# Second attention: at most three maxima in a step, the values one step later, the first keys' projection ahead of the first scores

**Profiler page.** How to read it: one execution, slowest core, us unless ns; L and a number is a source line. 1 busy time by engine, 2 the same in 40 slices (tenths; PEclk the granted TensorE clock), 3 DMA queues, 4 the chain that set the end, 5 groups by cost and what they waited for, 6 DMA issues and landing times. The chain is left out here.

```text
span 1541.4 us, 37800 instructions
## 1 busy us (share of the span) xinstructions
PE 1237.0 (80%) x13724; PEld 810.3 (53%) x13725; DVE 972.8 (63%) x2220; ACT 629.9 (41%) x1023; POOL 433.4 (28%) x373
## 2 busy tenths in 40 slices
PE   3788885379168979999999999999999999944873
PEld 2555563257124646566665655656556555633652
DVE  3445556311567758777787877877778778665333
ACT  2111114134114535555556555555555555631331
POOL 0000003357112422232423324223233242003662
PEclk9999995589558989999999999999999999966997
DMA  4679855865256877878878777787787778121113
GB/s 127 203 247 307 266 178 155 176 155 145 62 140 183 190 192 148 167 160 161 158 154 171 159 156 156 157 164 156 154 163 162 158 154 158 29 62 54 40 38 90
DMA packets 276829, 233.20 MB, mean 151 GB/s; under 512 B 65409, under 2 KB 261769, under 8 KB 276652
## 3 DMA queue, kind: packets, MB, share of 16 engines
q1 hardware_dynamic: 271484, 222.20, 62.8%
q0 software_dynamic: 4480, 8.01, 2.1%
q10 hardware_dynamic: 816, 2.36, 0.4%
HBM read 180.80 MB, written 51.81 MB: 151 GB/s over the span
## 5 line engine op out<-in xcount | busy, mean ns | idle before, releaser
L1458 DVE TENSOR_REDUCE at_mx<-at_psR 112x1 f32<-112x500 f32 x768 | 484.4, 673 | 49.8 <-PE at_psR L1279 49.8
L1379 ACT ACTIVATE at_prob<-at_psS 128x896 f32<-128x896 f32 (+1 forms) x384 | 352.0, 917 | 184.1 <-PE at_psS L1319 180.0
L1279 PE MATMUL at_psR<-all_kst,at_qmx 96*112 96x500 bf16 x768 | 278.1, 406 | 24.8 <-POOL at_qmx L1529 8.6
L1319 PE MATMUL at_psS<-at_qst,all_kst 120*128 120x112 bf16 (+1 forms) x3072 | 217.9, 214 | 8.5 <-DVE at_qst L1473 7.9
L1337 PE MATMUL at_psO<-at_prob,at_val 128*17 128x112 f32 x6144 | 222.8, 263 | 0.6 <-ACT at_prob L1379 0.5
L1319 PEld LDWEIGHTS at_psS<-at_qst,all_kst 120*128 120x128 bf16 (+1 forms) x3072 | 187.4, 102 | 57.6 <-issue 31.2
L1518 POOL TENSOR_TENSOR at_kparts<-at_krest,at_zeros 128x500 bf16<-128x500 f32 x90 | 112.0, 1244 | 334.8 <-DVE at_krest L1451 334.8
L1337 PEld LDWEIGHTS at_psO<-at_prob,at_val 128*17 128x17 f32 x6144 | 124.9, 97 | 122.1 <-issue 101.2
L1395 ACT COPY at_val<-at_psR 128x256 f32<-128x256 f32 (+2 forms) x224 | 73.2, 342 | 229.8 <-PE at_psR L1287 229.8
L1279 PEld LDWEIGHTS at_psR<-all_kst,at_qmx 96*112 96x112 bf16 x768 | 85.4, 130 | 98.5 <-issue 55.2
L1529 POOL TENSOR_TENSOR at_qmx<-at_qraw,at_qmask 96x896 bf16<-96x896 bf16 x32 | 60.0, 1875 | 260.1 <-DMA at_qraw<-q_parts 260.1
(11 more groups left out here) (263 smaller groups left out, 1478.2 us busy)
## 6 DMA issues: line engine op xcount, KB each, us to landing
all_kst<-k_parts SPq DMA_DIRECT2D x96, 375.0 KB, 6.7
k_parts<-at_kparts SPq DMA_DIRECT2D x270, 125.0 KB
va_side<-in_ctx SPq DMA_DIRECT2D x32, 768.0 KB, 7.4
va_ctxT<-in_ctxT SPq DMA_DIRECT2D x16, 1500.0 KB
all_kst<-k_parts SPq DMA_DIRECT2D x96, 250.0 KB, 7.6
at_ctxT<-in_ctxT SPq DMA_DIRECT2D x32, 750.0 KB, 4.8
all_kst<-k_parts SPq DMA_DIRECT2D x96, 125.0 KB, 8.2
ff_w<-in_L_w SPq DMA_DIRECT2D x32, 256.0 KB, 2.8
```

The lines of the kernel that those rows point to most:

```text
L1279: last = nc.tensor.matmul(R[0:PW, 0:KT], qmx[w][:, PW * p:PW * p + PW], kst[w][0:SR, p, KT * i:KT * i + KT], start=True, stop=True)
L1319: last = nc.tensor.matmul(psS[0:n, j % 2, p // 4, PW * (p % 4):PW * (p % 4) + PW], kst[u][:, p, P * j:P * j + n], qst[u][:, PW * p:PW * p ...
L1379: nc.scalar.activation(prob[j % 2][0:n, :].rearrange("p (a q) -> p a q", a=2), psS[0:n, j % 2, :, 0:QW // 2], ACT.Exp).then_inc(s_exp, 1)
L1458: v.reduce_max(mx[:, i, p:p + 1], R[0:PW, 0:KT], axis=AX_X).then_inc(freed, 1)
```

**Timings so far.**

| what | value |
|---|---|
| median of 3 runs | 1537.2 us (1533.19 to 1546.14) |
| the profiled execution | 1543.17 us, span 1541.4 us |
| TensorE matmul, VectorE, ScalarE busy in the span | 1237.0, 972.8, 629.9 us |
| TensorE busy of 280 us, from 540, 820 and 1100 us | 255.79, 263.02, 249.95 us |
| granted TensorE clock in these stretches | 0.98, 1.00, 0.96 |
| idle of TensorE ahead of the scores of step 0 at 1008.39 us, until the query rows were written | 0.24 us |
| start of the product for the rows unit of that body | 1006.91 us |
| two issues of the load of `ctxT`, one element apart | at 1003.60 and 1030.75 us |

**Task.**

```python
q = _split_heads(query_modal @ Wq.T + bq)
k = _split_heads(key_value_modal @ Wk.T + bk)
v = _split_heads(key_value_modal @ Wv.T + bv)
scale = HEAD_DIM ** (-0.5)
scores = jnp.einsum('bhnd,bhmd->bhnm', q, k) * scale
attn = jax.nn.softmax(scores, axis=-1)
x = jnp.einsum('bhnm,bhmd->bhnd', attn, v)
x = x.transpose(0, 2, 1, 3).reshape(query_modal.shape)
return x @ Wo.T + bo
```

**Patch.**

`MAXIMA` says how many products for maxima stand in each of the twelve steps. It goes from up to four in steps 0 to 8 to at most three in steps 0 to 9; they remain 24. `VALUES` is the step of the first of the six values units, which moves from 2 to 3, so that they stand in steps 3 to 8 instead of 2 to 7. The rows unit moves from step 10 to 11. On TensorE, the keys unit of step 0 is formed ahead of that step's scores instead of behind them, and the unit formed between the scores and the product with the values in step 0 is now the first maximum. The order in which the other engines take the units follows the same list.

```diff
@@ -1024,10 +1024,10 @@
     SCALE = float(HD) ** -0.5
     PARTS_Q = (0, 0, 0, 1, 1, 2)
     PW, QW = 2 * T, H * T
-    MAXIMA = (1, 1, 1, 4, 4, 3, 4, 3, 3, 0, 0, 0)
+    MAXIMA = (1, 1, 2, 3, 3, 3, 3, 3, 3, 2, 0, 0)
     BANKS = 3
     PLACE = 3
-    VALUES = 2
+    VALUES = 3
     VW = 2 * HD + 1
     qd = nc.dram_tensor("q_parts", (NPAIR, 6, 2, HD, NT * P), BF16, kind="Internal").ap()
     kd, kst = early.kd, early.kst
@@ -1097,7 +1097,7 @@
                     units[j].insert(PLACE, ("values", j - VALUES))
                 if ends and j == 5:
                     units[j].append(("out", 0))
-                if maxima and j == 10:
+                if maxima and j == 11:
                     units[j].append(("rows", 0))
             return units
 
@@ -1307,6 +1307,9 @@
 
                 for j in range(NCH):
                     g, n = NCH * b + j, min(P, S - P * j)
+                    waiting = list(units[j])
+                    if j == 0 and waiting and waiting[0].kind == "keys":
+                        form(waiting.pop(0))
                     if has(b, 0, B - 1):
                         if isinstance(b, int) and b == 0 and j == 0:
                             pe.wait_ge(s_ones, 32)
@@ -1320,7 +1323,6 @@
                                                     kst[u][:, p, P * j:P * j + n], qst[u][:, PW * p:PW * p + PW],
                                                     start=True, stop=True)
                         last.then_inc(s_S, 1)
-                    waiting = list(units[j])
                     if j < 10 and waiting:
                         form(waiting.pop(0))
                     if (j > 0 and has(b, 0, B - 1)) or (j == 0 and has(b, 1, B)):
```

**Forecast.** The prediction took TensorE to bound the second attention. A context wait of 1.8 us less a gain of 1.2 us, 0.6 us an element times 29, gave 17 us more: 1552 us, between 1528 and 1572.

**Effect.** The edit cost 5.1% of the run time.

| what | before | after |
|---|---|---|
| median | 1539.31 us | 1618.46 us (1612.47 to 1630.9, 6 runs) |
| ratio to before | 1 | 1.0508, 95% interval 1.0468 to 1.0548 |
| span of the profiled execution | 1541.4 us | 1629.1 us |
| from one load of `ctxT` to the next, near 1000 us | 27.5 us | 30.9 us |

The change makes the kernel slower by 5.1%, about 78 us. The distance of the loads is a mean, from 1003.60 to 1086.23 us over three elements before and from 969.90 to 1124.23 us over five after. It grew by 3.3 us in this stretch. The median before is of six runs, the three told ahead among them.

The account below looks back on a forecast made before the run.

Parts of the forecast that it names:

- direction and loop: Second attention: later last values delay the next context load, first keys wait; slower by over 1% at chance 0.50.
- The gain: Second attention's PSUM bank waits: three maxima a step instead of four recover 0.8 to 1.2 of 2.6 us an element.
- the waits for the query rows: Step 0 of the second attention: the first keys' projection, 1.06 us, fills the 0.24 us the first scores waited.
- The 75.1 us: Second attention's weight loads standing still for maxima and normalised sums on VectorE: 39.6, 25.9 and 9.6 us, 2.6 an element.
- the size of the wait: Ahead of first keys: load issued 0.8 us after step 9's scores, lands 5.5 after; TensorE waits about 1.8 us.
- the step that failed: Net per element in the second attention: 1.8 us of wait less 1.2 of gain, 0.6 us, no lower clock counted.
- The sum itself: Whole kernel: 0.6 us an element times 29, 17 us more, 1552 us predicted.
- The strongest way to the other side: Second attention: bank waits down over 2 us an element, context wait under 1.3; 1512 us, 25 less; over-1%-faster chance 0.17.

**Why the prediction was right in direction and wrong in size.**

**The main cause.** The last values of an element free the tile of the context, and the next context is loaded into it for the first keys of the next body. The change put the last values one step later, and so the load, by about 1.7 us against the scores of step 9. It lands after the first keys are due. TensorE idles some 2.1 us in each steady element, and behind most of these waits it runs at about half its clock for a while, 3.7 us at the place followed in the trace. The kernel went from 1539.31 to 1618.46 us, 5.1% more. With the values one step later as the only edit to the kernel before, the kernel took 1626.0 us, 5.5% more. With the values alone put back in the changed kernel, it took 1524.34 us against 1550.68 for the kernel before beside it, 1.6% less.

**Where the 78 us come from.** With the wait for the context taken out (the load went into a tile that nothing reads) the changed order stood at 0.9782 of the kernel before: 34 us gained. With the wait in place but filled with products that keep TensorE busy it stood at 1.0176: the wait costs 3.9%, 61 us. Unfilled, as changed, 1.0508: another 3.3%, 51 us. The sum is -34 + 61 + 51 = 78 us. The three ratios have intervals of 0.4 to 1.0% either way, so each term is good to some 15 us.

Twenty steady elements, from the sixth to the twenty-sixth load of the context issued after 540 us, give the same terms more closely. The kernel before, with the load apart, with the wait filled, and as changed (start and end; sum; TensorE busy; its granted clock is third from the end):

```profile
699.18:1253.13 553.95, 521.50 (x7104) 334.39 (x7108) 429.05 (x760) 304.98 (x441) 178.50 (x140) 1.00 0.79 159
685.88:1224.23 538.35, 513.55 (x7108) 334.47 (x7104) 431.07 (x761) 299.00 (x441) 179.00 (x140) 1.00 0.81 163
715.65:1294.10 578.45, 550.22 (x7304) 354.23 (x7307) 433.73 (x761) 298.88 (x441) 178.43 (x140) 1.00 0.76 152
722.43:1335.52 613.09, 543.04 (x7104) 351.28 (x7108) 441.07 (x761) 302.51 (x441) 178.94 (x140) 0.94 0.72 143
```

An element takes 27.70 us before, 26.92 with the load apart, 28.92 with the wait filled and 30.65 as changed: 0.78 us gained, 2.00 lost to the wait, 1.73 lost to what follows it. The last term is all in TensorE's busy time. Without the 41.3 us of the filling products the third kernel is busy for 508.9 us, and the changed one for 543.0 us with the same matmuls: 34.1 us in twenty elements, 1.7 each, at a granted clock of 1.00 and of 0.94.

**Right: direction and loop.** The prediction said slower, because the load of the context would be issued 0.8 us after the scores of step 9 and the keys would wait. The trace after has 0.80 us.

**The gain: nearly the size, by another way.** The prediction gave 0.8 to 1.2 us an element, 23 to 35 us in 29 elements, to fewer waits for a free PSUM bank, and counted 1.2 in its sum. With the load out of the way the steady elements are 0.78 us shorter, 0.16 us of it small waits for the context that the kernel before had. The rest of the 34 us is not in the steady stage: of the 27.6 us between the two profiled spans 15.6 lie in the twenty elements and 13.3 ahead of them, where the pipeline fills and the long wait for the context, 9.9 us before, is gone too. And the banks did not come free sooner. These are the matmuls' waits for the sums and the maxima in the twenty elements, the kernel before, then with the load apart:

```profile
PE at_psR L1287 <- DVE at_mx L1458: 5.0, 9, 1.4
PE at_psR L1279 <- DVE at_attn L1463: 3.9, 20, 0.2
...
PE at_psR L1289 <- DVE at_attn L1475: 8.8, 20, 0.4
PE at_psR L1297 <- DVE at_mx L1470: 7.5, 23, 1.6
```

They rose from 8.9 to 16.3 us. What fell are the waits for the query rows, 0.24 us an element, which the prediction had rightly seen the keys fill, and for the rows of maxima, from 10.4 us together to 0.5, and TensorE's busy time, from 521.5 to 513.6 us; what shortened the matmuls was not measured. The 75.1 us that the prediction began from were idle times of weight loads, which overlap with matmuls, and not time that TensorE lost: in the whole stage the matmuls waited 13.0 us for these two. That the gain came out near the forecast is in good part luck.

**Wrong: the size of the wait.** It was put at 1.8 us an element, with a landing 4.7 us after the issue. It was 2.28, or 2.11 in the steady elements: the landing took 5.0 us in the median, TensorE started its keys only 5.16 us after the issue, and it had reached them 3.7 us after the scores of step 9, as forecast. That is 0.3 to 0.5 us an element, 9 to 14 us in all.

**Wrong, and the step that failed: what the wait does to the clock was left out.** The prediction added up 1.8 us of wait less 1.2 us of gain, 0.6 us an element, and took TensorE to resume at the speed that it had; the slower work behind the wait stood in the sum at nothing, without a reason. The kernel before shows a granted clock of 0.96 to 1.00 in the stage, and its waits for the context are 0.25 to 0.84 us once the pipeline is filled. After a wait of 2.23 us the trace after grants 0.54 for 3.7 us, and keys, scores, a maximum and the product with the values take 3.73 us (1003.29 to 1007.02). In the kernel with the filled wait the same four take 2.15 us (1009.54 to 1011.69). That is 1.6 us at this place, and 1.7 us an element over the twenty, some 50 us in 29 elements. It is the largest miss: the net was 0.6 us an element as forecast and 2.96 as measured, and of the 2.4 between them the clock makes 1.7, the smaller gain 0.4 and the longer wait 0.2. The row to see it in stood in the trace before: behind the one long wait there, 9.88 us at 563.53, the two keys took 2.00 us instead of 1.06. The Trainium skill, "TensorE: Matmul & The Clock Gate", section "HAM oscillation — how this bites in real kernels", tells of this pattern, a wait for a load after which the next tile of work starts at half clock, each time round. The trace after agrees for most elements, with 1.75 us for 1.06 at the place above, but not for all, as the last section shows.

The sum itself has a small slip: 17 us more than the 1537.2 us before is 1554 us, and the prediction has 1552.

**Wrong: a meeting that was not seen.** The faster steps bring VectorE's copy of the queries under GpSimd's masking. The copy rises from 645 to 1013 ns in the mean. With the copy one step later the changed kernel took 1599.29 us, a ratio of 1.0359 instead of 1.0508, 23 us less. In its twenty steady elements (712.28 to 1305.37 us, 593.09 us in all) it is 20.0 us shorter than the changed kernel: 11.8 us are in the values' wait for a maximum, 16.6 to 4.8 us, and 8.8 in the busy time, at a granted clock of 0.96 instead of 0.94. So this overlaps with the terms above and is not a fourth one. The Trainium skill, "SBUF — State Buffer", section "Who interferes with whom", says that a VectorE copy in a two-port mode and a GpSimd instruction take a shared pair of ports in turn, the later one waiting for the whole of the other. The copy that starts 0.15 us after GpSimd's 1.88 us and ends 0.25 us after it agrees; that this copy is in such a mode was not tested.

**The strongest way to the other side** needed bank waits shorter by more than 2 us an element and a wait for the context under 1.3 us, and put the gain at 25 us. The kernel with the values alone put back, three maxima a step and the keys ahead of the scores, is 25 us faster than the kernel before (0.9836), and its wait for the context is 0.5 us. But it got there another way: its waits for maxima and sums are longer than before, 20.7 against 8.9 us in twenty elements. The number is met by luck.

**What to carry to other kernels.**

Before an item is moved in a software pipeline, find what it frees: the last reader of a tile starts the next load into it, and the spare time between landing and first use (here some 0.5 us at most, and none in seven of twenty elements) is all that the item can move. Price an idle time of TensorE like the ones here, 1.6 to 2.8 us in each element, twice, once for itself and once for the work behind it at the lower clock (here 2.0 and 1.7 us), and check in the profile what followed the long waits that the kernel already had. Read what TensorE loses to a full bank from the matmuls' waits, not from the idle time of its weight loads. The balanced maxima, the rows unit in the last step and the keys ahead of the scores are together worth 1.6% when the values stay where they were.

**What the runs showed of the hardware that was not expected.**

- A wait of 2.23 us was enough for the granted clock to fall from 1.00 to about half, though TensorE had been busy for the 6 us before it. Ten products that write nothing of use, in the same wait, kept it at 1.00 and made the kernel 3.3% faster.
- Not every wait of that size did so before the keys were done: in the changed kernel the keys behind a wait of 2.14 us (at 848.99 us) took 1.11 us, behind one of 2.23 us 1.75 us, behind one of 2.71 us 2.04 us, and behind one of 1.80 us (at 727.17 us) also 2.04 us. What decides it was not tried. Over the twenty steady elements it came to 1.7 us each.
- A copy of 96x896 bf16 on VectorE took from 379 to 2067 ns in the changed kernel. It took 0.38 or 0.39 us where none of GpSimd's maskings, 1.88 us each, was running as it began, also at 1181.37 us, where one began 0.01 us after it; where the masking had begun before it and ran on by 1.0 us or more, as in 14 of 29 copies, it took 1.2 to 2.1 us and ended about 0.25 us after it.
